# A graph layer with a normalised residual: the weight product moved behind the summed rows, and scale factors made tile by tile

## What was changed

`y` is now `dinv * x`, without the weights; the weights are applied at the end, to the sums of a row block (`zacc`), in place of the transposes back. Scale factors are made for one to four tiles of 128 rows at a time. More blocks come a second time in natural order: 47 in place of 28. The blocks in the transposed order are read in units of 1 MiB that hold 128 columns of four row blocks, so that 48 of the 64 reads are made of runs of 2 KB for each partition and row block where they were runs of 8 KB; natural rows are read by 128 rows, also in runs of 2 KB. Four row blocks fill all eight banks of the accumulator; passes alternate between row blocks 0 to 3 and 4 to 7, and at each change of pass the banks are copied, later added, to `zacc`. The last 16 blocks are taken row block by row block. GpSimd adds the identity.

The order of the work:

```diff
-STREAM1 = [(0, 0), (1, 0), (2, 0), (0, 1), (1, 1), (2, 1), (3, 0), (2, 2),
...
+SUMMED_FROM = [0, 1, 1, 3, 0, 0, 6, 6]
+PASSES = [(LOWER, range(0, 4)), (HIGHER, range(0, 8)), (LOWER, range(4, 12)), (HIGHER, range(8, 16)),
+          (LOWER, range(12, 20)), (HIGHER, range(16, 24)), (LOWER, range(20, 24))]
+WIDE = [(half, jt) for half, tiles in PASSES for jt in tiles]
+ROWS = [(k, g) for k in range(B) for g in (6, 7)]
...
+DEGREES = {OPENS[1]: (1, 2), OPENS[3]: (3,), OPENS[6]: (6, 7)}
...
+SUMS = {0: (1, 4), 1: (6, 8), 2: (3, 4), 3: (6, 8), 5: (6, 8)}
...
+AFTER = {4: 2, 5: 2, 7: 2, 8: 2, 10: 2, 11: 2, 12: 1, 13: 1, 14: 1, 15: 1, 16: 2, 17: 2, 18: 2, 19: 2}
+AFTER.update({n: 1 for n in range(21, 41)})
...
+GROUPS = [(0, 1), (1, 2), (2, 3), (3, 4), (4, 6), (6, 7), (7, 8), (8, 10), (10, 12), (12, 16), (16, 20),
+          (20, 24), (24, 28), (28, 32)]
+MADE = {6: [4], 8: [5], 9: [6], 14: [7], 16: [8], 21: [9], 29: [10], 37: [11], 45: [12], 46: [13]}
```

The loads (`AFTER` says how many pieces of natural rows follow a unit, `MADE` after which unit a group's factors are made):

```diff
+                if n < W0:
+                    half, jt = WIDE[n]
+                    j, u = jt // T, jt % T
+                    src = at[j * B + half:j * B + half + T, :, u * R:(u + 1) * R].rearrange("k p r -> p k r")
+                    sp.dma_start(dst.rearrange("p (k r) -> p k r", k=T), src).then_inc(raw_loaded[s], 16)
+                else:
+                    k, g = ROWS[n - W0]
+                    sp.dma_start(dst, at[g * B + k]).then_inc(raw_loaded[s], 16)
...
+                t, tiles, first, count = NATS[m]
+                k = t // T
+                b, a = upper(k) + first, t % T * R
+                s = m % NAT_SLOTS * BLK
+                dst = natx[:, s:s + count * tiles * R].rearrange("p (b r) -> p b r", b=count)
+                src = nat[b:b + count, :, a:a + tiles * R].rearrange("b p r -> p b r")
+                sp.dma_start(dst, src).then_inc(nat_loaded[m % NAT_SLOTS], 16)
```

The copies out of the banks on VectorE (ScalarE copies the even banks of the first two passes), and its order from the fifth unit on:

```diff
+            def spill(i):
+                half, _ = PASSES[i]
+                for k in range(T):
+                    for c in range(CT):
+                        to = zacc[:, half + k, c, :]
+                        if i < 2:
+                            if c:
+                                closes_done(dve, i, k, c)
+                                nc.vector.tensor_copy(to, z[k][c][:, :]).then_inc(spilled_v, 1)
+                        else:
...
+                            nc.vector.tensor_tensor(to, to, z[k][c][:, :], ALU.add).then_inc(spilled_v, 1)
...
+            for n in range(4, UNITS):
+                take_half(n, 0)
+                take_half(n, 1)
+                if n - 1 in CLOSES:
+                    spill(CLOSES.index(n - 1))
+                if n in DEGREES:
+                    take_degrees(n)
+                if n < W0:
+                    sum_turned(n)
+                for i in MADE.get(n, []):
+                    scale_factors(i)
+                    lo_of_y(i)
...
```

The weights on TensorE:

```diff
-                    for c in range(CT):
-                        s = t % 2 * C + c * P
-                        last = nc.tensor.transpose(side[t // 2][:, s:s + P], zt(k)[:, c, t * P:(t + 1) * P],
-                                                   ident[:, :])
...
+                    for c in range(CT):
+                        last = nc.tensor.matmul(product(e, t), zacc[:, e, c, t * P:(t + 1) * P], ws[:, c, :],
+                                                start=(c == 0), stop=(c == CT - 1))
```

More of the change, by code:

```diff
@@ L40 @@
 NAT_SLOTS = 3
[L41 to L56, removed]
+XS_SLOTS = 4
+X_SLOTS = 6
+SUMMED_FROM = [0, 1, 1, 3, 0, 0, 6, 6]
 def untransposed(k):
-    return list(range(low(k), B)) + [j for j in range(low(k)) if (k, j) == COPIED]
+    return list(range(SUMMED_FROM[k], B))
 def upper(k):
     return sum(len(untransposed(r)) for r in range(k))
-STREAM1 = [(0, 0), (1, 0), (2, 0), (0, 1), (1, 1), (2, 1), (3, 0), (2, 2),
-           (3, 1), (3, 2), (4, 0), (3, 3), (4, 1), (4, 2), (4, 3), (5, 0),
-           (4, 4), (5, 1), (5, 2), (5, 3), (5, 4), (5, 5)]
@@ L76 @@
[L76 to L93, removed]
-def schedule():
[L98 to L103, removed]
+def schedule():
+    return [(k, [(j * B + k, j) for j in range(B)]) for k in range(B)]
@@ new lines, with subtiles, pass_of, pieces @@
+SUMS = {0: (1, 4), 1: (6, 8), 2: (3, 4), 3: (6, 8), 5: (6, 8)}
+SLOT_OF_SUM = {1: 0, 2: 1, 3: 2, 6: 3, 7: 4}
+def subtiles(n):
+    if n < W0:
+        half, jt = WIDE[n]
+        return [(half + i, jt) for i in range(T)]
+    k, g = ROWS[n - W0]
+    return [(k, g * T + i) for i in range(T)]
+def pass_of(n):
+    return max(i for i in range(len(PASSES)) if OPENS[i] <= n)
+def pieces():
+    out = []
+    for k in range(B):
+        js = untransposed(k)
+        for t in range(k * T, (k + 1) * T):
+            if t == 0:
+                out += [(t, 1, i, 2) for i in range(0, B, 2)]
+            elif len(js) > 2:
+                h = (len(js) + 1) // 2
+                out += [(t, 1, 0, h), (t, 1, h, len(js) - h)]
+            elif t % 2 == 0:
+                out.append((t, 2, 0, 2))
+    return out
@@ new lines, with nat_of, nats_after @@
+NATS = pieces()
+SUM_COLS = 5
+BY_VECTOR = [1, 3, 5, 7, 9]
+def nat_of(t):
+    return [m for m, (a, c, _, _) in enumerate(NATS) if a <= t < a + c]
+AFTER = {4: 2, 5: 2, 7: 2, 8: 2, 10: 2, 11: 2, 12: 1, 13: 1, 14: 1, 15: 1, 16: 2, 17: 2, 18: 2, 19: 2}
+AFTER.update({n: 1 for n in range(21, 41)})
+def nats_after(n):
+    first = 10 + sum(c for m, c in AFTER.items() if m < n)
+    return range(first, first + AFTER.get(n, 0))
+GROUPS = [(0, 1), (1, 2), (2, 3), (3, 4), (4, 6), (6, 7), (7, 8), (8, 10), (10, 12), (12, 16), (16, 20),
+          (20, 24), (24, 28), (28, 32)]
@@ L179, in build, with order @@
         y_ready = sem("y_ready")
-        z_copied = sem("z_copied")
-        z_added = sem("z_added")
+        spilled_a = sem("spilled_a")
+        spilled_v = sem("spilled_v")
+        z_ready = sem("z_ready")
         turned = sem("turned")
         relu_done = sem("relu_done")
+        added = sem("added")
         normed = sem("normed")
         step = sem("step")
[L187 to L192, removed]
         HALVES = [(0, T // 2), (T // 2, T)]
[L196 to L204, removed]
+        LAST = UNITS - 1
+        DIAG = {n: [i for i, (k, jt) in enumerate(subtiles(n)) if jt // T == k] for n in range(UNITS)}
+        DIAG = {n: at_ for n, at_ in DIAG.items() if at_}
+        DIAG_DONE = {n: i + 1 for i, n in enumerate(DIAG)}
+        SUMMED = {}
+        for i, (_, tiles) in enumerate(PASSES):
+            for n in range(OPENS[i], OPENS[i] + len(tiles)):
+                first = n == OPENS[i] and i in (0, 1)
+                SUMMED[n] = max(SUMMED.values(), default=0) + (i in SUMS and not first)
+        V_DONE = [sum(v <= m for v in BY_VECTOR) for m in range(len(NATS))]
+        A_DONE = [m + 1 - V_DONE[m] for m in range(len(NATS))]
+        CLOSES = [OPENS[i + 1] - 1 for i in range(len(PASSES) - 1)]
+        def order(n):
+            return [1, 2, 3, 0] if n in DEGREES else [0, 1, 2, 3]
         def raw_at(n, a=0, size=BLK):
@@ L223, in xslot, with product, closes_done @@
             return natx[:, s * T * C:(s + 1) * T * C].rearrange("p (t c) -> p t c", c=C)
[L225 to L233, removed]
-            else:
-                for n in range(start, stop):
-                    body(n)
+        def product(e, t):
+            s = e % T if e < B - 1 else 0
+            return z[s][t // 2][:, t % 2 * C:(t % 2 + 1) * C]
+        def closes_done(eng, i, k, c):
+            n = CLOSES[i]
+            if k % 2 and c:
+                eng.wait_ge(halves_used, 2 * n + k // 2 + 1)
+            else:
+                eng.wait_ge(closed, 6 * i + [1, 3, 4, 6][k] + (c if k % 2 == 0 else 0))
+        ROW_CLOSED = 6 * len(CLOSES)
         block = ctx.enter_context(nc.Block())
@@ L308, in _ @@
[L308 to L316, removed]
-                load_raw(n)
[L318 to L322, removed]
@@ new lines, in _ @@
+            load_nat(0)
+            load_nat(1)
+            load_xs(0)
+            load_nat(2)
+            load_nat(3)
+            load_raw(0)
+            load_nat(4)
+            load_nat(5)
+            load_raw(1)
+            load_nat(6)
+            load_nat(7)
+            load_xs(1)
+            load_raw(2)
+            load_nat(8)
+            load_nat(9)
+            load_raw(3)
+            for n in range(4, UNITS):
+                load_raw(n)
+                for m in nats_after(n):
+                    load_nat(m)
+                if n in (5, 8, 11, 14, 17, 18, 25, 26, 33, 34, 39, 40, 44, 45):
+                    load_xs([5, 8, 11, 14, 17, 18, 25, 26, 33, 34, 39, 40, 44, 45].index(n) + 2)
+                if n == 46:
+                    sp.dma_start(ws[:, :, :], w).then_inc(w_loaded, 16)
+                if n == 47:
+                    sp.wait_ge(nat_summed, A_DONE[-1])
+                if 48 <= n < 48 + X_SLOTS:
+                    sp.dma_start(xslot(n - 48), x[n - 48]).then_inc(x_loaded[n - 48], 16)
@@ L360, in _ @@
```

(253 more changed lines are left out.)

564 lines of the change are left out of this document (110 added, 454 removed).

## What the kernel has to compute

```python
deg = jnp.sum(adj, axis=1)
dinv = (deg + 1.0) ** (-0.5)
aug = dinv[:, None] * (adj + jnp.eye(n)) * dinv[None, :]
h = jax.nn.relu(aug @ x @ weight)
x = _layernorm(x + h, axis=-1)          # over the 256 columns, eps 1e-5
```

## The kernel as it stood

| | |
|---|---|
| time, median of 3 runs | 428.71 us (428.06 to 428.93) |
| span of the profiled execution | 424.4 us |
| TensorE busy | 398.4 us, 94% |
| VectorE busy | 323.9 us, 76% |
| ScalarE busy | 229.4 us, 54% |
| bytes read, written | 105.12 MB, 4.19 MB |
| DMA queue's packets | 16992, 67.2% of the 16 DMA engines' span |

### One profiled run, no edit

How to read it: one execution, slowest core, us unless ns; L and a number is a source line. 1 busy time by engine, 2 the same in 40 slices (tenths; PEclk the granted TensorE clock), 3 DMA queues, 4 the chain that set the end, 5 groups by cost and what they waited for, 6 DMA issues and landing times.

```text
span 424.4 us, 5298 instructions
## 1 busy us (share of the span) xinstructions
PE 398.4 (94%) x1840; PEld 332.5 (78%) x1840; DVE 323.9 (76%) x468; ACT 229.4 (54%) x411; POOL 0.7 (0%) x6
## 2 busy tenths in 40 slices
PE   5884997999999999999999999999999999999992
PEld 4663785888888888888888888888888888888891
DVE  1646757999899997989798874767966894478845
ACT  2656576998885785554543353543545444354411
POOL 0000000000000000000000000000000000000000
PEclk9996998999999999999999999999999999999998
DMA  8999897989879597555365945575668577544101
GB/s 322 405 378 424 341 408 286 427 327 425 340 292 422 212 386 273 188 209 198 112 234 202 418 173 199 180 262 174 226 225 320 187 253 254 198 156 192 51 0 50
DMA packets 17016, 109.63 MB, mean 258 GB/s; under 512 B 1888, under 2 KB 1888, under 8 KB 5216
## 3 DMA queue, kind: packets, MB, share of 16 engines
q1 hardware_dynamic: 16992, 109.32, 67.2%
HBM read 105.12 MB, written 4.19 MB: 258 GB/s over the span
## 4 chain that ended last, share of the span: by engine, by line
PE 89%; DMA 7%; DVE 2%; ACT 1%; issue 1%; SPq 0%; DVEq 0%
PE z L887 25%; PE z L889 25%; PE z L888 25%; PE side L845 5%; DMA xts<-in_xt 3%; DMA natx<-in_nat 3%; PE side L933 2%; PE degsum L859 1%; PE side L887 1%; PE side L888 1%; PE side L889 1%; PE z L916 1%; PE z L915 1%; PE z L914 1%; ACT natx L397 1%
## 5 line engine op out<-in xcount | busy, mean ns | idle before, releaser
L887 PE MATMUL z<-hi,y 128*128 128x512 f32 x472 | 186.7, 396 | 8.5 <-DVE y L656 8.5
L374 ACT ACTIVATE hi<-raw 128x1024 fp32r<-128x1024 f32 (+1 forms) x128 | 132.8, 1061 | 100.9 <-PE z L889 98.8
L888 PE MATMUL z<-lo,y 128*128 128x512 f32 x472 | 185.2, 392 | 0.0
L889 PE MATMUL z<-hi,y 128*128 128x512 f32 x472 | 185.1, 392 | 0.0
L620 DVE TENSOR_TENSOR lo<-raw,hi 128x1024 fp32r<-128x1024 f32 (+1 forms) x128 | 152.4, 1221 | 24.2 <-ACT hi L374 24.1
L887 PEld LDWEIGHTS z<-hi,y 128*128 128x128 f32 x472 | 89.6, 190 | 26.9 <-issue 5.6
L889 PEld LDWEIGHTS z<-hi,y 128*128 128x128 f32 x472 | 89.5, 190 | 19.0
L888 PEld LDWEIGHTS z<-lo,y 128*128 128x128 f32 x472 | 89.4, 189 | 18.3
L397 ACT ACTIVATE natx<-natx 128x512 f32<-128x512 f32 x84 | 51.8, 623 | 12.5 <-DMA natx<-in_nat 12.5
L597 DVE TENSOR_TENSOR colsum<-colsum,raw 128x2048 f32<-128x2048 f32 x20 | 45.8, 2291 | 0.3
L845 PE MATMUL side<-ws,xts 128*128 128x256 f32 x128 | 31.0, 399 | 9.4 <-DMA xts<-in_xt 8.5
(11 more groups left out here) (45 smaller groups left out, 186.5 us busy)
## 6 DMA issues: line engine op xcount, KB each, us to landing
raw<-in_at SPq DMA_DIRECT2D x64, 1024.0 KB, 5.2
natx<-in_nat SPq DMA_DIRECT2D x28, 1024.0 KB, 8.1
xts<-in_xt SPq DMA_DIRECT2D x8, 512.0 KB, 5.3
natx<-in_x SPq DMA_DIRECT2D x8, 512.0 KB, 7.2
out<-natx SPq DMA_DIRECT2D x7, 512.0 KB, 4.2
out<-natx SPq DMA_DIRECT2D x2, 256.0 KB, 2.0
ws<-in_w SPq DMA_DIRECT2D x1, 256.0 KB, 2.7
```

The source lines that it names most:

```text
L374: nc.scalar.activation(split_at(hi, n, h * HALF, HALF), raw_at(n, h * HALF, HALF), ACT.Copy).then_inc(hi_ready, 1)
L887: nc.tensor.matmul(z[c][:, :], y_hi, hi[:, a:a + R], start=opens, stop=False)
L888: nc.tensor.matmul(z[c][:, :], y_hi, lo[:, a:a + R], start=False, stop=False)
L889: done = nc.tensor.matmul(z[c][:, :], y_lo, hi[:, a:a + R], start=False, stop=closes)
```

## Timing with the edit

The kernel now needs 3.6% more time.

The changed kernel takes 443.71 us (median of 4 runs, 442.5 to 444.23) where the kernel before, with one run more, takes 428.56 us: a ratio of 1.0365 (95% interval 1.0334 to 1.0395), 15 us slower.

A forecast was written before the change was run, and what follows sets the result against it. TensorE was taken as the bound from 68.8 us, loads before; 43 + 318 + 30 + 13.5, about 404 us, with 6 us of stalls gave a span near 410, time 414. Predicted: 413 us, 8 in 10 for 400 to 430.

The forecast's parts named there:

- 6 us of stalls: After the change, where scale factors wait for natural rows, VectorE stands in order ahead of the next lo part: 6 us.
- TensorE bounds the kernel before from 68.8 us on: Kernel before, 68.8 to 410.9 us: TensorE is the bound, with 63 blocks in 342 us.
- Ahead of that only `x @ weight` and one block get done: Kernel before, first 69 us: loads at the DMA limit, 399 GB/s, leave only x @ weight and one block done.
- 5.3 us a block: Blocks behind the first pass: 5.3 us each without transposes and degree matmuls, 318 us for 60 blocks.
- First product near 13 us and first pass done near 43 us: Head after the change: 2 MB of rows suffice to start; four units of 3 MiB take 7.9 us each at 399 GB/s.
- Weights 30 us and tail 13.5 us: End of the changed kernel: weights cost 8 x 3.73 = 30 us in TensorE's full part; the 13.5 us tail stays.
- The time 4.3 us longer than the span: Whole kernel: measured time exceeds the span by 4.3 us, so a span of about 410 us gives 414 us.
- Runs of 2 KB at only about 340 GB/s: Loads up to unit 37: it comes at 264 us, time about 455 us; any slower result was given chance 0.14.

## Afterwards

### Why the prediction was wrong: the weights left the place where they were nearly free

**Main cause.** The forecast was 413 us, 15 us faster than before; the kernel took 443.7 us, 15 us slower. The loss is the weight product's move. In the kernel before its 31 us of TensorE stood in the first 55 us, among waits for loads. Leaving the weights out of that kernel altogether gave 0.9884 of its time, so there they cost 5.0 us. At the end they stand in the stretch where TensorE is never idle for long: 8 x 3.45 = 27.6 us, in place of 8 x 0.87 = 7.0 us of transposes. With this part of the change alone the kernel before took 442.6 us, 14.0 us more: TensorE stood idle for 42.5 us of its head, and the first product that needs the second row block's `y` came only 5.5 us earlier (63.31 us in place of 68.81). The whole change took 443.7 us. Leaving the weights out of the changed kernel gave 424.6 us, 0.9910 of the time before.

**The tile-by-tile order was a real lead, and it was spent again.** The forecast's gain rested on an earlier start, and it came. The old order is here the kernel before with the weights moved to the end and nothing else changed. With the weights at the end in both, the changed kernel's fourth unit (a unit is as many products as a block) starts at 44.67 us, where the old order gets to its fourth block at 63.31 us, 18.6 us later. But the spans are 442.6 and 440.6 us. By the two traces the lead went in two places:

- From there to the last product. TensorE waits 9.8 us in small gaps, against 0.1 us in the old order, most of them ahead of unit starts between 70 and 153 us, for loads, sums and bank copies that stand in order ahead of it, and 5.0 us go at the lower clock behind such gaps, against 2.5 us in the old order. The groups of the changed kernel from 44.6 to 419.9 us (the 10.6 us hold the 2.4 us wait just at 44.67) show the gaps:

```profile
L706 PE MATMUL z<-hi,y 128*128 128x512 f32 x480 | 191.2, 398 | 10.6 <-DVE lo L470 4.2 <-ACT zacc L393 3.1 <-DVE y L519 2.4
...
L667 PE MATMUL z<-ones,colsum 128*128 128x1 f32 x40 | 4.7, 246 | 1.6 <-issue 1.6
```

- Behind the last product. 22.7 us in the changed kernel, two weight products in it, 6.9 us at 3.45 us each; 10.3 us in the old order, with half of one, 1.7 us. That is 7.2 us more, 4.4 of them a wait of TensorE for the last sums, and 1.5 of them the slower clock of the product behind that wait.

Together that is 19.4 us of the 20.6 us between a lead of 18.6 us and a span 2.0 us longer. These are readings of traces. Runs stand behind them in part: with 10 MiB less of natural rows to load the kernel was 4.2 us faster, with runs of 4 to 8 KB in place of 2 KB 6.7 us. With the last sums taken first it was 2.4 us faster, which is not clear of the noise.

**The steps of the forecast.** Its sum was 43 us for the first pass, 318 us for 60 blocks, 43.5 us for weights and tail and 6 us of stalls, a span of 410 us; the span was 442.6 us. No single step turned the sign. Three terms were too small, the first pass by 9 us, the blocks by 8 us and the stalls by 12 us, together 29 of the 32.6 us; the rest stays open. The first two alone bring the forecast to about the time before.

- TensorE bounds the kernel before from 68.8 us on: right. Ahead of that only `x @ weight` and one block get done: wrong. Three blocks were done by then, 16 us of products at 5.44 us each, and the weights' 31 us: 47 us of needed work in the 69 us that the forecast took for mostly lost. Little more than 20 us of the old head were idle or slow. This is why the head looked like a large gain: the forecast had the price of the weights at the end right, and did not ask what they had cost where they stood. In its sum the miscount enters only through the next step.
- 5.3 us a block, from 63 blocks in 342 us where there were 61: too small. Products follow one another every 0.227 us in both kernels, so a block of 24 takes 5.44 us. On 60 blocks that is 8 us.
- First product near 13 us and first pass done near 43 us: too early. The first product started at 19.62 us and the fourth unit at 44.67 us, and the pass was over near 52 us. The fourth piece of the first tile's rows waits for the first to be summed, because there are three buffers; and the loads moved 387 GB/s, not 399. Some 9 us.
- Weights 30 us and tail 13.5 us: right in sum. Six weight products of 3.45 us and the 22.7 us behind the last product make 43.4 us.
- 6 us of stalls: the waits alone are 9.8 us. The degree matmuls (4.7 us busy) and 3.4 us lost at half clock behind two gaps after the first pass were not counted, so it is 18 us.
- The time 4.3 us longer than the span: too much. In the runs that have both, the time is 1.6 to 1.8 us longer.
- Runs of 2 KB at only about 340 GB/s, the forecast's way to a slower end: not what happened. They reached 387 GB/s; with long runs the same stretch moved 421 GB/s, and the kernel was still 2.1% slower than before. The Trainium skill's page "DMA: Bandwidth & Descriptors" (Specifications) names 512 B as the least transfer for line rate; here 2 KB runs do not have the full rate yet, and the measurement decides. The fabric ceiling of 435 GB/s that the Trainium skill gives in the same table is not reached by the 421 GB/s of that stretch.

### What to carry to other kernels

A head that waits for loads is not an empty head: count the instructions that it gets done, by the groups of a window, before an earlier start is booked as a gain. Work that stands under loads can be nearly free there, and its full price comes due when it moves to where the same engine is the bound: here 5 us became 20 us. When a change has two parts, run each alone: here the earlier start of one part was spent again in gaps and in the tail, and covered nothing that could be measured of the other's price.

### What the runs showed of the hardware

Products of 128x512 start every 0.227 us at a granted clock of 1.00, in both kernels and in long stretches without a gap, where 512 columns at 2.4 GHz would be 0.213 us, an estimate from the upper level of the clock alone. From the timeline of the kernel before and of the changed one:

```profile
229.66 0.39 PE L887 MATMUL z<-hi,y 128*128 128x512 f32 x1
229.89 0.39 PE L888 MATMUL z<-lo,y 128*128 128x512 f32 x1
230.11 0.39 PE L889 MATMUL z<-hi,y 128*128 128x512 f32 x1
```
```profile
229.63 0.39 PE L706 MATMUL z<-hi,y 128*128 128x512 f32 x1
229.85 0.39 PE L707 MATMUL z<-lo,y 128*128 128x512 f32 x1
230.08 0.39 PE L708 MATMUL z<-hi,y 128*128 128x512 f32 x1
```

Some gaps of two to four microseconds cost more than themselves. After the waits at the change of pass the changed kernel's products start every 0.43 us for 3.4 us, at the lower level of the clock (1.2 GHz, a granted clock of 0.50 from 108 to 110 us), and then every 0.23 us again:

```profile
104.48 0.47 PE L706 MATMUL z<-hi,y 128*128 128x512 f32 x1 [3.09 <-ACT zacc L393]
...
105.96 0.50 PE L706 MATMUL z<-hi,y 128*128 128x512 f32 x1 [0.54 <-DVE zacc L541]
...
107.30 0.63 PE L707 MATMUL z<-lo,y 128*128 128x512 f32 x1
107.73 0.63 PE L708 MATMUL z<-hi,y 128*128 128x512 f32 x1
108.15 0.63 PE L706 MATMUL z<-hi,y 128*128 128x512 f32 x1
```
```profile
106.00:108.00 2.00, 2.00 (x6) 1.62 (x7) 2.00 (x4) 2.00 (x3) 0.47 (x1) 0.65 1.05 386
108.00:110.00 2.00, 2.00 (x6) 1.52 (x6) 1.62 (x3) 2.00 (x3) 0.00 (x0) 0.50 1.06 389
110.00:112.00 2.00, 2.00 (x10) 1.63 (x9) 1.63 (x2) 1.05 (x2) 0.47 (x1) 0.99 1.05 386
```

That is 1.7 us each time; from 45 us to the last product it happened three times, near 46, 107 and 155 us, 5 us in all. It does not follow every gap: behind the waits of 3.17 us ahead of 36.53 us and of 1.73 us ahead of 84.11 us the products ran at the full clock. The Trainium skill's page "TensorE: Matmul & The Clock Gate" (Part 1, "What's actually happening") says that the throttled state is the default and activity releases it; the slow start of the first products at 19.62 us, 0.43 us apart until about 24.5 us, fits that by its spacing, though the profile's clock reads 1.00 there, so that the level itself is not shown.
